# A spectral layer and an attention layer in one launch: distance tables made early, and ScalarE writing part of the bias into PSUM

**Profiler page.** The page is one execution under the profiler, slowest core; times in us unless marked ns, Lnnn a source line. Parts: engine busy times, 40 slices in busy tenths (PEclk is TensorE's granted clock), DMA queues, the critical chain, the costliest instruction groups (busy, mean ns, idle before and its releaser), DMA issues.

```text
span 10372.1 us, 345836 instructions
## 1 busy us (share of the span) xinstructions
PE 9606.5 (93%) x139471; PEld 4590.9 (44%) x139471; DVE 7181.1 (69%) x24584; ACT 5674.1 (55%) x11896; POOL 963.2 (9%) x862
## 2 busy tenths in 40 slices
PE   7888851699999999999999999999999999999998
PEld 4444430244444444444444444444444444444444
DVE  3555540577777777777777777777777777777774
ACT  1111100266666666666666666666666666666665
POOL 0222220100100010001000100011001100110001
PEclk8888875699999999999999999999999999999999
DMA  2444434100110011001100110011001100110000
GB/s 54 86 85 87 85 85 31 49 10 16 35 29 11 14 36 31 11 14 36 32 10 14 34 34 9 15 31 34 11 15 30 29 17 13 33 28 19 10 13 15
DMA packets 443040, 324.25 MB, mean 31 GB/s; under 512 B 75495, under 2 KB 436424, under 8 KB 440520
## 3 DMA queue, kind: packets, MB, share of 16 engines
q1 hardware_dynamic: 433988, 299.91, 12.5%
q10 hardware_dynamic: 7488, 2.77, 0.5%
HBM read 197.66 MB, written 104.87 MB: 29 GB/s over the span
## 4 chain that ended last, share of the span: by engine, by line
PE 75%; ACT 3%; DMA 2%; SPq 1%; issue 1%; DVE 0%; POOL 0%; ACTq 0%; POOLq 0%; DVEq 0%
PE l_ps L1006 51%; PE l_ps L1084 22%; ACT p L1187 2%; DMA sums_scratch<-ctx_raw 1%; PE l_ps L1099 1%; PE l_ps L1115 1%; ACT rows L1179 1%; PE l_ps L1116 0%; PE l_ps L1102 0%; SPq L842 0%; DMA sums<-sums_scratch 0%; PE l_ps L1096 0%; SPq L837 0%; SPq L830 0%; DMA stacks_scratch<-parts 0%
## 5 line engine op out<-in xcount | busy, mean ns | idle before, releaser
L1187 ACT ACTIVATE p<-l_ps 128x448 f32<-128x448 f32 x10976 | 5263.9, 543 | 2691.4 <-PE l_ps L1006 2683.9
L1228 DVE CUSTOM_DVE_ANT_0 summed<-l_ps,pair_bias 128x448 f16<-128x448 f32 x9408 | 5379.8, 619 | 1792.0 <-PE l_ps L1006 1776.2
L1006 PE MATMUL l_ps<-ks,qs 64*64 64x448 f16 x21952 | 3925.8, 355 | 59.3 <-DVE partial L1228 35.0
L1006 PE MATMUL l_ps<-high,id 64*64 64x448 f16 x21952 | 3928.9, 354 | 27.6 <-ACT p L1187 3.0
L1006 PE MATMUL l_ps<-qs,ks 64*64 64x448 f16 x21952 | 3922.7, 354 | 0.0
L1006 PE MATMUL l_ps<-low,id 64*64 64x448 f16 x21952 | 3902.4, 352 | 0.7 <-issue 0.7
L1006 PE MATMUL l_ps<-rows,pick_row 64*64 64x448 f16 x21952 | 3874.2, 349 | 0.0
L1084 PE MATMUL l_ps<-p,v 128*32 128x448 f32 x22400 | 2413.9, 547 | 0.0
L1006 PEld LDWEIGHTS l_ps<-high,id 64*64 64x64 f16 x21952 | 1204.1, 106 | 1493.8 <-issue 981.0
L1006 PEld LDWEIGHTS l_ps<-ks,qs 64*64 64x64 f16 x21952 | 1204.1, 106 | 877.0 <-DVE partial L1228 573.6
L1006 PEld LDWEIGHTS l_ps<-qs,ks 64*64 64x64 f16 x21952 | 1205.6, 106 | 394.0 <-issue 0.4
(11 more groups left out here) (130 smaller groups left out, 4285.7 us busy)
## 6 DMA issues: line engine op xcount, KB each, us to landing
stacks_scratch<-parts SPq DMA_DIRECT2D x448, 112.0 KB
x<-in_x SPq DMA_DIRECT2D x16, 1568.0 KB
ks<-stacks_scratch SPq DMA_DIRECT2D x32, 784.0 KB, 9.6
qs<-stacks_scratch SPq DMA_DIRECT2D x224, 112.0 KB, 2.8
recip<-inverse_scratch SPq DMA_DIRECT2D x448, 56.0 KB, 2.0
h_scratch<-x SPq DMA_DIRECT2D x8, 1568.0 KB
w_scratch<-x SPq DMA_DIRECT2D x8, 1568.0 KB
mh<-h_scratch SPq DMA_DIRECT2D x64, 196.0 KB
```

Of the source, the lines that this page charges most:

```text
L1006: last = nc.tensor.matmul(ps[h * BT:(h + 1) * BT, bank, 0:CH], lhs(part, h), rhs(part, h), start=start, stop=True, skip_group_check=not start)
L1187: nc.scalar.activation(p[unit % PB][:], ps[:, bank_of(unit), 0:CH], ACT.Exp).then_inc(exp_done, 1)
L1228: nc.vector.tensor_tensor_reduce(summed[unit % 2][:], ps[:, AB + unit % MAXIMA, 0:CH], bias.rearrange("p s t -> p (s t)"), 1.0, LOWEST, AL ...
```

**Old kernel.**

| | us | share of the span |
|---|---|---|
| median of 3 runs | 10369.0 | |
| profiled execution, its own time | 10373.92 | |
| its span, first to last instruction | 10372.1 | |
| TensorE busy with matmuls | 9606.5 | 93% |
| VectorE busy | 7181.1 | 69% |
| ScalarE busy | 5674.1 | 55% |
| GpSimd busy | 963.2 | 9% |

**Task.**

```python
# layer 0
freq = rfft(z); low, high = freq[..., :COF], freq[..., COF:]
rec = irfft(concat([low, high * (abs(high) >= param)]))[..., ::2]
z = z + einsum('bli,oi->blo', rec, mlp_w)        # once along h (h1), once along w (w1)
y = h1 * b + w1 * a + c * (a + b)                # a, b: means of h1, w1 through a matrix; c = x @ mlp_c
# layer 1
dist = abs(hh[:, None] - hh[None, :]) + abs(ww[:, None] - ww[None, :])
scores = einsum('bhqd,bhkd->bhqk', q, k) / sqrt(16) + spatial_bias[:, 0][dist]
ctx = einsum('bhqk,bhkd->bhqd', softmax(scores), v)
out = layernorm(ctx @ wo + bo + x)
```

**Modification.**

**Tables.** `prepare_layer0` now also loads a smaller `pick` (59 x 3136, the distances from one corner) and a 0/1 matrix `mirror`, makes the quarter plane by seven matmuls between its two halves, sends it through HBM to put rows on partitions, and mirrors it by two matmuls into the 111 x 111 `plane` in SBUF. In image 0 of `layer0`, SP stores eight shifted copies of the plane to HBM and loads seven of the thirteen strips (`load_strips`, `EARLY`) into `near`, which stays in SBUF and later serves as `v[0]` and five of the `p`. `prepare_tables` loads the other six strips and makes `high`, `low` and `pair_full`, which replaces `pair_bias` and is float32.

**Seeds.** A slot is "seeded" if its number in the block is 2, 6, 10, ... 38 and the units that held its two banks before are early enough. In the slot before, ScalarE copies the bias from `pair_full` into the two banks, and TensorE leaves out the four bias halves of that slot: `query_key` adds onto what is there.

**Later steps.** `invert` moves from slot 9 to 13, its DMAs from 10 and 11 to 14 and 15, `divide` from 14 to 19, the mix from 27 to 28. In the set-up of layer 1 the loads no longer wait for the memsets, and x comes first.

```diff
@@ prepare_layer0
+                if r == 0:
+                    pe.wait_ge(dist_loaded, 48)
+                    for f in range(H * W // FAR):
+                        if f >= 3:
+                            pe.wait_ge(line_copied, f - 2)
+                        nc.tensor.matmul(ps[0:1, 4 + f % 3, 0:FAR], dist[:], pick[:, f * FAR:(f + 1) * FAR],
+                                         start=True, stop=True).then_inc(picked, 1)
+            pe.wait_ge(quarter_in, 16)
+            pe.wait_ge(line_copied, H * W // FAR)
+            nc.tensor.matmul(ps[0:W, 4, 0:DIAG], quarter[:], mirror[:], start=True, stop=True).then_inc(plane_ready, 1)
+            pe.wait_ge(plane_copied, 1)
+            nc.tensor.matmul(ps[0:DIAG, 5, 0:DIAG], half_plane[:], mirror[:], start=True, stop=True).then_inc(plane_ready, 1)
+def load_strips(eng, scr, near, half, first, count, done):
+
+    t = scr["planes"]
+    for ih in range(BW):
+        p0 = half * BT + ih * BW
+        src = bass.AP(t.tensor, t.offset + (first * BW + BW - 1 - ih) * SPAN, [[DIAG * SPAN, BW], [STRIP, count], [1, STRIP]])
+        eng.dma_start(near[p0:p0 + BW, :, 0:STRIP], src).then_inc(done, 16)
@@ layer0, SP, image 0
+                    for iw in range(BW):
+                        sp.dma_start(scr["planes"][iw], w["plane"][:, BW - 1 - iw:BW - 1 - iw + SPAN]).then_inc(scr["planes_kept"], 16)
+                    sp.wait_ge(scr["planes_kept"], BW * 16)
+                    for half in range(2):
+                        load_strips(sp, scr, w["near"], half, 0, EARLY, scr["near_in"])
@@ prepare_tables
+            load_strips(sp, scr, late, 0, EARLY, NR - EARLY, late_in)
...
+            load_strips(act, scr, late, 1, EARLY, NR - EARLY, late_in_too)
+            act.wait_ge(scr["near_in"], 2 * BW * 16)
             for r in range(NR):
+                if r == EARLY:
+                    act.wait_ge(late_in, BW * 16)
+                    act.wait_ge(late_in_too, BW * 16)
                 nc.scalar.copy(block_rows(w["high"][:, r]), near_rows(r)).then_inc(rounded, 1)
+                nc.scalar.copy(block_rows(w["pair_full"][0:BT, r]), near_rows(r)[0:BT, PAIR_FROM:NR]).then_inc(full_done, 1)
@@ layer1
-        I_ROWS, I_MIX = NP - LEAD + 2, 27
+        I_ROWS, I_MIX = NP - LEAD + 2, 28
+        def is_seeded(s):
+
+            i = s % NP
+            if not 0 <= s < N * NP or i % 4 != 2 or i >= 42:
+                return False
+            last = [ring[place[unit] - RING] for unit in (2 * s, 2 * s + 1)]
+            return all(isinstance(unit, int) and unit <= 2 * s - 2 for unit in last)
@@ layer1, TensorE
                 a_unit, b_unit = 2 * ep, 2 * ep + 1
+                if a_unit in seed_number:
+                    query_key(b_unit - 2)
+                    pe.wait_ge(seeded, seed_number[b_unit] + 1)
+                    query_key(a_unit)
+                    maximum(b_unit - 2)
+                    maximum(a_unit)
+                    if mp <= N * NP:
+                        max_unit(2 * mp - 1)
+                    if mp < N * NP:
+                        max_unit(2 * mp)
+                    return
@@ layer1, ScalarE
+            def seed(unit):
+
+                n, i = divmod(unit // 2, NP)
+                kh, kw = key_blocks(i // 2)[0]
+                first = NB - 1 - kw - PAIR_FROM
+                act.wait_ge(exp_done, ring[place[unit] - RING] + 1)
+                nc.scalar.copy(ps[:, bank_of(unit), 0:CH].rearrange("p (s t) -> p s t", t=BT),
+                               w["pair_full"][:, n % NB - kh + NB - 1, first:first + NB, :]).then_inc(seeded, 1)
...
+                for unit in (2 * s + 2, 2 * s + 3):
+                    if unit in seed_number:
+                        seed(unit)
@@ layer1, VectorE
-                        bias, tile = w["pair_bias"][:, kc - c + NB - 1, s0:s0 + NB, :], r * 2 + e
+                        bias, tile = w["pair_full"][:, kc - c + NB - 1, s0:s0 + NB, :], r * 2 + e
...
-                if n >= 1 and i == 9:
+                if n >= 1 and i == 13:
                     invert(n - 1)
```

More of the change, by code:

```diff
@@ L161, in _ @@
                 nc.scalar.copy(w["G"][r][:, ct, hf * HALF:(hf + 1) * HALF], ps[0:KT, 2 + k % 2, 0:HALF]).then_inc(g_copied, 1)
+                if k == 2 * NK - 1:
+                    for n in range(H * W // FAR):
+                        act.wait_ge(picked, n + 1)
+                        nc.scalar.copy(line[:, n * FAR:(n + 1) * FAR], ps[0:1, 4 + n % 3, 0:FAR]).then_inc(line_copied, 1)
+            act.wait_ge(plane_ready, 1)
+            nc.scalar.copy(half_plane[:], ps[0:W, 4, 0:DIAG]).then_inc(plane_copied, 1)
+            act.wait_ge(plane_ready, 2)
+            nc.scalar.copy(plane[:], ps[0:DIAG, 5, 0:DIAG]).then_inc(plane_copied, 1)
         @block.vector
@@ L584, in prepare_tables @@
         sem = lambda n: ctx.enter_context(nc.semaphore(n))
[L585 to L591, removed]
+        late = sb("late", [128, NR - EARLY, STRIP + 8])
@@ L592, in prepare_tables @@
+        late_in, late_in_too = sem("late_in"), sem("late_in_too")
+        rounded, low_done = sem("tab_rounded"), sem("tab_low_done")
+        full_done, lower_done = sem("tab_full_done"), sem("tab_lower_done")
         block = ctx.enter_context(nc.Block())
-        pieces = [(i, min(512, N - i)) for i in range(0, N, 512)]
-        near_rows = lambda r: near[:, r * BW:(r + 1) * BW, :].rearrange("p h (s w) -> p s h w", w=BW)
+        strip = lambda r: w["near"][:, r, 0:STRIP] if r < EARLY else late[:, r - EARLY, 0:STRIP]
@@ L595, in prepare_tables @@
+        near_rows = lambda r: strip(r).rearrange("p (h s w) -> p s h w", s=NR, w=BW)
         block_rows = lambda t: t.rearrange("p s (h w) -> p s h w", w=BW)
[L597 to L604, removed]
@@ L606, in _ @@
         @block.sync
         def _(sp):
[L608 to L616, removed]
@@ L784, in layer1 @@
         bank_of = lambda holder: EB + place[holder] % RING
+        def is_seeded(s):
[4 more added lines that the diff above has]
+            return all(isinstance(unit, int) and unit <= 2 * s - 2 for unit in last)
+        seeds = [unit for s in slots if is_seeded(s) for unit in (2 * s, 2 * s + 1)]
+        seed_number = {unit: number for number, unit in enumerate(seeds)}
         def emptied(eng, holder):
@@ L1117, in side @@
                 last.then_inc(side_ready, 1)
+            side(SIDE_X, 0)
             pe.wait_ge(loaded, LOADS * 16)
@@ L1122, in _ @@
             for m in range(NB):
-                for step in range(4):
+                for step in range(0 if m else 1, 4):
                     side(SIDE_X + step, m)
             pe.wait_ge(folded_in, 17)
+            pe.wait_ge(tables_set, 4)
             for s in slots:
@@ L1352, in two_layers @@
         w = {"ident": keep(whole, "ident_sb", [128, 128]), "flags": keep(whole, "flags_sb", [128, 4])}
+        scr["planes_kept"], scr["near_in"] = [whole.enter_context(nc.semaphore(n)) for n in ("planes_kept", "near_in")]
+        w["plane"] = keep(whole, "plane", [DIAG, DIAG])
+        w["near"] = keep(whole, "near", [128, EARLY, STRIP + 8])
         with ExitStack() as first:
```

110 lines of the change are left out of this document (61 added, 49 removed).

**After the run.** The edit saved 2.4% of the run time.

The changed kernel takes 10121.09 us (median of 4 runs, 10117.58 to 10126.41); beside it the kernel before takes 10367.56. The ratio is 0.9763, with a 95% interval of 0.9746 to 0.9780. The forecast was 10118, range 9990 to 10210.

The account below looks back on a forecast made before the run. Bound: a 5.63 us attention cycle, VectorE's maximum-unit chain nearly tied with TensorE's 5.58. From 10373.92 us: +6 - 277 - 14 + 121 - 41 - 26 - 20 = -251, so 10123; median 5 lower, 10118; range 9990 to 10210.

Parts of the forecast that it names:

- Regular seeds: Attention cycles of layer 1: 911 seeds shorten TensorE's work but not the chain through VectorE; booked 0, at most 46 us.
- the projections': 84 projection steps inside seeded cycles, where TensorE sets the pace: a seed pays 0 to 0.38 us there; -20 us.
- Slot 2: Second slot of a block: seeds queue behind ScalarE's exponentials of slot 1, weighing 1.15 us later in 105 blocks; +121 us.
- Price of a seed: ScalarE's copy of the bias into PSUM: 0.43 us behind one another, hidden in regular cycles with about 0.25 us to spare.
- rival 3: Seeds are slow and every regular cycle waits for ScalarE; gain gone from 0.67 us a seed, 10640 at 0.8; chance 0.05.
- Tables: Stage between the layers: falls from 302 us to 26 (24 to 65), six strips loaded in it; -277 us.
- Preparation: Before layer 0: seven matmuls of 5.3 us on TensorE and two small ones with copies, about 1; +6 us.
- set-up: Start of layer 1: loads go out at once, x first, 16 us to the first projection instead of 30; -14 us.
- Rival 4: Image 0 of layer 0: SP is held by the planes; 10158 us in all, chance 0.09.
- Inverse: Inverse of the sums four slots later: VectorE's 14 stalls waiting for the sums, 40.8 us, go away; -41 us.
- Mix: Mix one slot later: its cycle falls from 8.24 to 7.56 us, a later one grows 0.2, in 56 blocks; -26 us.
- VectorE's float32 bias: VectorE's maximum units read the bias as float32 instead of float16, 620 ns against 0.62 us; booked 0.

**Why the prediction was right, step by step.**

- **Regular seeds, booked at 0.** Right, and for the reason given: 5.62 us a cycle, waits on VectorE at units 3, 5 and 7, 30.3 us for all of them together with the projections' (booked -20), and 213 as soon as VectorE has half the work.
- **Slot 2, booked at +121.** The place, the cause and the size held: 3.24 us to the weighing (3.2 forecast), +124.5 in the ledger and 110.6 by undoing it. This part of the change costs more than all its other seeds bring.
- **Price of a seed.** 0.46 us behind one another, 0.43 assumed; rival 3 began at 0.67. The copy from SBUF into PSUM took 554 ns, the copy of the same 448 columns from PSUM to SBUF 538, and ScalarE's squares of 448 columns from SBUF to SBUF in layer 0 took 577. By the Trainium skill's "ScalarE: Activation LUTs", section "Step-by-step: what each stage is for", PSUM is the faster destination for ScalarE. The rows leave some 20 ns for that, and since source or operation differs among the three, no run here isolates it.
- **Tables, booked at -277.** A term of the sum that was mis-sized: the stage took 39 us, not 26, inside the bounds of 24 to 65. The load of the late strips was put at 210 GB/s and ran at 88, with a DMA share of 0.49. That is half of the engines' time, and each transfer has eight rows outermost. The rule of the Trainium skill, "DMA: Bandwidth & Descriptors", section "Why a DMA increments its semaphore by 16 and not by 1", which the prediction held against the old load, gives eight engines for the new ones; the share agrees. I applied it to the load that goes and not to those that come. Fewer engines are not the whole of it: divided by its share of 16 engines, the late load moved 11 GB/s a busy engine and the loads at the start 17; why it is slower there stays open.
- **Preparation, +6, and set-up, -14.** TensorE's seven matmuls took 5.42 us (5.3 booked); the set-up is 16.3 us from the last copy to the first projection (16 booked). Layer 0 nevertheless ended 3 us earlier than before, which made up a part of the tables' error; with the same layer 0 the first weighing came at 1744.5 to 1753.1 in the runs with the full reduction and seven early strips, so 6 us can't be told there. Rival 4 is out.
- **Inverse, booked at -41.** Right in mechanism, too small: the cycles gained 59.6 us, and undoing it costs 77.2. I booked the waits, 40.8 us in 14 blocks; cycle 1 of these blocks lost 52.4 in the kernel before.
- **Mix, booked at -26.** The stretch gained 27.4, in part for another reason: with the mix left at 27, 16.9 us come anyway. "After three slots instead of two, VectorE catches up" is true of the mix cycle, with seeds (8.02 against 7.58) and without (8.24 against 7.65; 7.56 forecast), and so is the 0.2 booked for a later cycle (5.78 to 5.97). Without seeds cycles 5 to 7 gain 20.8, near the forecast. But in the changed kernel the move brings 10.5 there and loses 9.3 in cycles 10 and 1, which the sum did not have: as a gain of this change it is nothing.
- **VectorE's float32 bias, 0.** 620 ns a unit, as before.

The errors have both signs (tables +13, inverse -19), so the total is closer than its parts: that it came within 3 us is luck.

**What to carry to other kernels.**

Work taken off an engine pays only where the chain that closes the loop gets shorter: find the instruction that the late buffer waits for, and see whether the edit moves it. When one such chain is loosened, look at every other ring of buffers that starts in the same place; here, as the rows are read above, VectorE's three banks and ScalarE's four both wait for the first group behind the weighing. And work handed to an idle engine is free only where its queue is idle: the same seed cost nothing behind a weighing and 0.6 us where exponentials stood ahead of it.

**What was not expected of the hardware.**

Loads of eight rows each, sixteen of them issued from two queues, had a DMA share of 0.49 and moved 88 GB/s for 2.56 MB and for 3.41 MB, where the loads at the start of the kernel moved 210 at a share of 0.77. ScalarE's copy of 448 columns took 554 ns from SBUF into PSUM and 538 from PSUM into SBUF.
